# The query product moved from the second stage to the context in the first, in a two-stage fused transformer kernel

## The diff under test

In the second block (nx Wq Wk^T) ctx^T is regrouped as nx (Wq Wk^T ctx^T). The folded weights are formed the other way round (the operands of the setup product change places), and a new step of stage A, `keys`, multiplies them with the turned context `ctxT_a`: for each of two column halves two matmuls of 512 columns and a ScalarE copy into `ctx_q`, as many and as large as the two `query` steps of stage B that go. `match` multiplies `hB` with `ctx_q`. The DMA that copied the turned context goes, with the waits on it; the copy of the unturned context stays, and `evidence` now waits for it. `keys` uses PSUM bank 4 and stands among the units of the second attention; it also runs in the round without stage B, and in the last round with stage A. `BESIDE` is replaced.

```diff
-    for step, i in zip([("ln", 3), ("turn_next", 0), ("turn_next", 1), ("ctx_next", 0), ("ctx_next", 1)], at):
+    for step, i in zip([("keys", 0), ("keys", 1), ("ln", 3), ("turn_next", 0), ("turn_next", 1), ("ctx_next", 0), ("ctx_next", 1)], at):
...
-    + with_next(attention_steps(1), (12, 19, 22, 26, 29))
+    + with_next(attention_steps(1), (6, 9, 14, 21, 24, 28, 31))
...
-    + [("residual_b", 0), ("lnb", 4), ("turn_b", 4), ("query", 0), ("query", 1), ("match", 0), ("normalise", 0)]
+    + [("residual_b", 0), ("lnb", 4), ("turn_b", 4), ("match", 0), ("normalise", 0)]
...
-BESIDE = [1, 1, 0, 1, 0, 0, 2, 1, 0, 2, 1, 0, 2, 1, 0, 1, 2, 0, 3, 1, 0, 2, 1, 0, 0, 1, 3, 1, 0, 1, 0, 0, 1, 2,
-          1, 2, 2, 2, 3, 1, 2, 2, 1, 2, 3, 2, 2, 1, 2, 3, 3, 2, 1, 1, 1, 1, 0, 1, 0, 1, 2, 1, 0, 1, 3, 0, 0, 0,
-          0, 0, 0, 0]
+BESIDE = [1, 1, 0, 1, 0, 0, 2, 1, 1, 0, 2, 0, 0, 2, 0, 2, 2, 0, 2, 2, 1, 1, 1, 0, 0, 0, 3, 2, 0, 0, 1, 0, 1, 0,
+          1, 2, 3, 1, 4, 1, 3, 1, 1, 0, 0, 2, 0, 1, 2, 5, 0, 2, 1, 3, 1, 3, 2, 1, 0, 1, 1, 2, 0, 1, 0, 0, 3, 0,
+          0, 1, 0, 0, 0, 0]
...
-A_WITHIN = two("x3", "ctx3")
+A_WITHIN = two("kq", "x3", "ctx3")
...
-                    sp.dma_start(ctxT_b[:, :, :], ctxT_a[:, :, :]).then_inc(R["moved"], 16)
...
+                elif name == "keys":
+                    ps, f = fill_a(("kq", k))
+                    for kk in range(KC):
+                        last = mm(ps[:, :], w_query[:, kk, k * P:(k + 1) * P], ctxT_a[:, kk, :],
+                                  start=kk == 0, stop=kk == KC - 1)
+                    last.then_inc(f, 1)
...
-                elif name == "query":
-                    ps, f = fill_b(("query", k))
-                    if k == 0:
-                        has(use_b("x4", 0))
-                        has(use_b("x4", 1))
-                    for kk in range(KC):
-                        last = mm(ps[:, :], w_query[:, kk, k * P:(k + 1) * P], hB[:, kk, :],
-                                  start=kk == 0, stop=kk == KC - 1)
-                    last.then_inc(f, 1)
                 elif name == "match":
                     ps, f = fill_b(("match", 0))
-                    pe.wait_ge(R["moved"], 32 * now[0])
-                    has(use_b("query", 0))
-                    has(use_b("query", 1))
+                    for c in range(KC):
+                        has(use_b("x4", c))
+                        has(use_a("kq", c, now[0] - 1))
                     for b in range(G):
                         for kk in range(KC):
-                            last = mm(ps[:, b * P:(b + 1) * P], qs[:, kk, b * P:(b + 1) * P],
-                                      ctxT_b[:, kk, b * P:(b + 1) * P], start=kk == 0, stop=kk == KC - 1)
+                            last = mm(ps[:, b * P:(b + 1) * P], hB[:, kk, b * P:(b + 1) * P],
+                                      ctx_q[:, kk, b * P:(b + 1) * P], start=kk == 0, stop=kk == KC - 1)
                     last.then_inc(f, 1)
...
+                elif name == "keys":
+                    if now[0]:
+                        b, n = use_b("match", 0)
+                        act.wait_ge(filled[b], n + 1)
+                    copied(ctx_q[:, k, :], use_a("kq", k))
...
-                elif name == "query":
-                    copied(qs[:, k, :], use_b("query", k))
```

More of the change, by code:

```diff
@@ L147 @@
 A_BETWEEN = two("k2", "y1", "v2", "x2", "q2")
-A_WITHIN = two("x3", "ctx3")
+A_WITHIN = two("kq", "x3", "ctx3")
 A_AFTER = [("v3", 0), ("y2", 0), ("y2", 1), ("v3", 1)]
 A_USE = uses(A_BEFORE + A_BETWEEN + A_WITHIN + A_AFTER, (4, 5), {n: 4 for n in A_WITHIN})
-A_USE_LAST = uses(A_BEFORE + A_BETWEEN + two("y2"), (4, 5))
+A_USE_LAST = uses(A_BEFORE + A_BETWEEN + two("kq", "y2"), (4, 5), {n: 4 for n in two("kq")})
 FIRST_67 = 3
@@ L157 @@
     + [(n, m) for m in range(MC) for n in ("a", "b")]
-    + two("down", "x4", "query") + [("match", 0), ("weights", 0)] + two("evidence")
+    + two("down", "x4") + [("match", 0), ("weights", 0)] + two("evidence")
     + [("router", 0), ("router", 1)] + [("expert", j) for j in range(EC + 2)]
@@ L265, in program @@
         xnb = sb("xnb", [P, G, C])
-        qs = xnb[:, :, :].rearrange("p (k g) c -> p k (g c)", k=KC)
-        evT = qs
+        evT = xnb[:, :, :].rearrange("p (k g) c -> p k (g c)", k=KC)
         mix = xnb
@@ L277, in program @@
         ctx_b = sb("ctx_b", [P, G, C])
-        ctxT_b = sb("ctxT_b", [P, KC, T])
+        ctx_q = sb("ctx_q", [P, KC, T])
         ctxT_a = sb("ctxT_a", [P, KC, T])
@@ L483, in round_ @@
                     sp.dma_start(ctx_b[:, :, :], ctx_a[:, :, :]).then_inc(R["moved"], 16)
-                    sp.dma_start(ctxT_b[:, :, :], ctxT_a[:, :, :]).then_inc(R["moved"], 16)
                     if r + 1 < NG:
-                        sp.wait_ge(R["moved"], 32 * (r + 1))
+                        sp.wait_ge(R["moved"], 16 * (r + 1))
                         sp.dma_start(ctx_a[:, :, :], ctx_d[r + 1]).then_inc(R["loaded"], 16)
@@ L590, in setup_product @@
                         for jj in range(KC):
-                            last = mm(ps[:, kk * C:(kk + 1) * C], WqT[:, jj, kk * P:(kk + 1) * P], WkT[:, jj, :],
+                            last = mm(ps[:, kk * C:(kk + 1) * C], WkT[:, jj, kk * P:(kk + 1) * P], WqT[:, jj, :],
                                       start=jj == 0, stop=jj == KC - 1)
@@ L879, in step_b @@
                     ps, f = fill_b(("evidence", k))
+                    pe.wait_ge(R["moved"], 16 * now[0])
                     has(use_b("weights", 0))
@@ L1053, in step_a @@
                         copied(ctxT_a[:, c, :], use_a("ctx1", c))
+                elif name == "keys":
[3 more added lines that the diff above has]
+                    copied(ctx_q[:, k, :], use_a("kq", k))
                 elif name == "ctx_next":
-                    act.wait_ge(R["moved"], 32 * (now[0] + 1))
                     copied(ctxT_a[:, k, :], use_a("ctx3", k))
```

## What the kernel has to compute

```
x  = x + gate * self_attn(ln(x))
x  = x + gate * topk_cross_attn(ln(x), ctx)        # 16 heads, 16 best keys of each
x  = x + gate * swiglu(ln(x))
# second block
nx = layer_norm(x, gamma, beta)
scores   = (nx @ Wq) @ (ctx @ Wk).T / 16           # one head over 256 channels
evidence = softmax(scores) @ (ctx @ Wv)
combined = concat(nx, evidence, anchor)
...                                                # router, three experts, gate, output weights
out = x + sigmoid(gate) * (routed @ out_w + out_b)
```

## Baseline

| what | value |
|---|---|
| three timed runs, median (lowest to highest) | 3574.18 us (3568.3 to 3576.51) |
| profiled execution, own time; span of its trace | 3566.8 us; 3565.0 us |
| mean granted TensorE clock, share of full speed | 0.979 |
| busy in the span: PE matmuls / VectorE / ScalarE / GpSimd | 94% / 68% / 52% / 5% |
| chain that ended last, by engine | PE 77%, DVE 15%, ACT 4%, issue 2%, SPq 2% |
| `ctx_b` and `ctxT_b` copies, each 16 DMAs of 512 KB | 2.9 us and 3.6 us to landing |

### Profiler output for the unedited kernel

One profiled execution on the slowest core, in us unless ns is written; L12 is line 12 of the kernel. 1 busy time (PEld: TensorE's weight loads), 2 busy tenths in 40 slices (PEclk: granted clock), 3 DMA queues, 4 the chain that ended last, 5 costly groups with the idle time before them and its releaser, 6 DMA issues.

```text
span 3565.0 us, 55532 instructions
## 1 busy us (share of the span) xinstructions
PE 3362.9 (94%) x17868; PEld 2114.7 (59%) x17868; DVE 2418.3 (68%) x11464; ACT 1864.7 (52%) x5692; POOL 167.5 (5%) x272
## 2 busy tenths in 40 slices
PE   6779999999999999999999999999999999999979
PEld 4446665666656566665656666566666656666545
DVE  1575948668595876849577585867759486685932
ACT  3445555554555555465555545555455555545523
POOL 0000000000000000000000000000000000000000
PEclk7889999999999999999999999999999999999989
DMA  6001000010000101000010100001010000100000
GB/s 213 30 7 36 6 14 30 13 36 13 31 10 10 36 13 36 13 19 20 11 36 13 36 7 23 20 13 36 13 36 6 14 30 13 36 13 17 12 3 6
DMA packets 76256, 87.53 MB, mean 25 GB/s; under 512 B 13330, under 2 KB 68478, under 8 KB 75454
## 3 DMA queue, kind: packets, MB, share of 16 engines
q1 hardware_dynamic: 75966, 83.99, 7.0%
HBM read 58.61 MB, written 8.59 MB: 19 GB/s over the span
## 4 chain that ended last, share of the span: by engine, by line
PE 77%; DVE 15%; ACT 4%; issue 2%; SPq 2%; POOL 0%; DVEq 0%; POOLq 0%; ACTq 0%
PE bank L906 22%; PE bank L836 13%; PE bank L850 6%; PE bank L736 6%; PE score L687 6%; PE score L699 5%; PE bank L758 3%; PE bank L771 3%; PE bank L921 3%; PE bank L721 3%; DVE left L1235 3%; DVE left L1245 3%; DVE prob L1255 2%; DVE top L1232 2%; DVE top L1242 2%
## 5 line engine op out<-in xcount | busy, mean ns | idle before, releaser
L1033 ACT ACTIVATE prob<-score,neg_max 128x128 f32<-128x128 f32 x2048 | 654.3, 374 | 573.9 <-DVE neg_max L1238 506.3
L836 PE MATMUL bank<-hB,w_m 128*128 128x512 f32 x1024 | 472.1, 600 | 11.3 <-ACT hB L1017 9.7
L921 PE MATMUL bank<-w_e,hidden 128*128 128x256 f32 x1536 | 370.0, 388 | 31.7 <-DVE xnb L1406 31.7
L906 PE MATMUL bank<-hB,w_e 128*128 128x512 f32 x768 | 364.1, 596 | 0.0
L1048 ACT ACTIVATE probT<-score 128x1024 f32<-128x1024 f32 x256 | 262.7, 1026 | 192.5 <-PE score L699 192.5
L906 PE MATMUL bank<-xnb,w_e 128*128 128x512 f32 x768 | 362.5, 594 | 0.0
L1128 ACT ACTIVATE z<-bank,vectors 128x128 f32<-128x128 f32 x896 | 257.0, 380 | 172.6 <-PE bank L906 171.2
L1220 DVE TENSOR_REDUCE rowmax<-score 128x4 f32<-128x512 f32 x256 | 173.8, 679 | 230.7 <-PE score L687 229.3
L921 PEld LDWEIGHTS bank<-w_e,hidden 128*128 128x128 f32 x1536 | 282.0, 194 | 80.1 <-DVE xnb L1406 37.5
L699 PEld LDWEIGHTS score<-ident,prob 128*128 128x128 f32 x2048 | 240.0, 142 | 131.0 <-issue 68.8
L699 PE MATMUL score<-ident,prob 128*128 128x128 f32 x2048 | 271.8, 277 | 42.1 <-DVE prob L1255 39.8
(11 more groups left out here) (194 smaller groups left out, 4852.6 us busy)
## 6 DMA issues: line engine op xcount, KB each, us to landing
gate_of<-gates SPq DMA_DIRECT2D x48, 512.0 KB, 3.8
x_in<-in_x SPq DMA_DIRECT2D x16, 512.0 KB, 5.0
ctx_a<-in_ctx SPq DMA_DIRECT2D x16, 512.0 KB, 3.8
ctx_b<-ctx_a SPq DMA_DIRECT2D x16, 512.0 KB, 2.9
ctxT_b<-ctxT_a SPq DMA_DIRECT2D x16, 512.0 KB, 3.6
out<-xnb SPq DMA_DIRECT2D x64, 128.0 KB, 1.7
w_ada<-in_L_xcond_w_ada SPq DMA_DIRECT2D x1, 2304.0 KB, 8.4
w_m<-in_L_xcond_w_m SPq DMA_DIRECT2D x1, 2048.0 KB, 13.4
```

The costliest lines, as they stand in the source:

```text
L836: last = mm(ps[:, :], w_m1[:, kk, c0:c0 + P], hB[:, kk, :], start=kk == 0, stop=kk == KC - 1)
L906: last = mm(bank[b][:, :], w[:, k0 + kk, c0:c0 + P], source[:, kk, :], start=k0 + kk == 0, stop=k0 + kk == 2 * KC - 1)
L921: mm(o, hidden[:, j, k * P:(k + 1) * P], w, start=j == chunks[0], stop=False)
L1033: last = f_(prob[:, k % 2, j, :], score[:, k % 2, j, :], ACT.Exp, scale=float(D) ** -0.5, bias=neg_max[:, k % 2, j:j + 1], **kw)
```

## Measured

About level: a run takes 0.3% less time than it did.

The changed kernel takes 3561.02 us (median of 19 runs, 3558.46 to 3568.41) against 3574.89 us (19 runs, 3566.12 to 3577.51): a ratio of 0.997, 95% interval 0.9962 to 0.9977, or 8 to 14 us. The times of both kernels fall in two groups some 8 us apart, with 4 of the 19 runs of before and 10 of the 19 of the change in the lower one, so the medians differ by more (13.9 us) than either group does (about 8 us), and both traces are of the lower group: spans of 3565.0 us before, 3559.2 us after. The forecast was 3553 us, 21 us less: the direction held, and by the ratio (11 us) half of the size came.

The account below looks back on a forecast made before the run. TensorE was taken to bound the woven rounds. Terms of -32 - 17 + 26 - 7 + 3 = -27 us gave 3547 us, put at 3553 us for likely new small waits, range 3528 to 3578 us.

Parts of the forecast that it names:

- The two waits that were to go: Woven rounds: most of TensorE's 31.7 us wait for the mix's drain and 17 of 28.7 us before first-attention values go.
- The wait at the transposes: At turn_x, without the query matmuls, TensorE waits about 1.7 us for the normalised rows, 26 us over 15 rounds.
- The last round: In the last round the query matmuls and the copy behind them stand bare, so 7.3 us go.
- Round 0 and the DMA: Round 0 gains the keys, up to 3.6 us, where TensorE has idle time; nobody waited for the DMA copy.

## Afterwards

### Why the prediction had the direction right and the size wrong

**The main cause.** The changed kernel is only 0.3% faster (3574.89 to 3561.02 us by the medians, 3565.0 to 3559.2 us by the two traces) because what the new order of the steps gave, moving the eight query matmuls took back. They had stood for 3.44 us between the values of the second attention and the transposes of its layer-normed rows, and in that time VectorE finished the rows and emptied the bank that the transposes write to. Without them TensorE waits there 2.35 us in each of 15 rounds, 35.4 us more in all, and behind the wait the granted clock falls from 1.00 to about half in 12 rounds, which costs 20 us more. With both, the 15 rounds that weave the two stages take 3158.2 us before and 3158.2 us after; what is left between the traces comes from the last round.

**The two waits that were to go: right.** The prediction took some 32 us from TensorE's wait for VectorE to drain the mix of the experts, and 17 us from its wait for the probabilities' copy ahead of the values that end the first attention. The wait for the mix (31.7 us) vanished and the other fell by 16.7 us (28.7 to 12.0). The order does it alone: with only the new table, and the query matmuls left in place, both waits fell by as much and the kernel took 3541 us, less than with the whole change.

**The wait at the transposes: the step that failed.** The prediction put it at 1.7 us a round, 26 us, reading when the normalised rows were ready. The wait came where it was foreseen, but the term was mis-sized twice; in all it came to about 55 us (35.4 of wait and 20 of clock).

- It looked at one of the two things that the transposes wait for. They write into the PSUM banks that the value product filled, and VectorE empties those only after the rows: 0.81 us after them in the trace. The query matmuls had covered that as well. With the first of these copies moved ahead of the rows, into VectorE's own wait for GpSimd, the wait fell from 2.35 to 1.61 us, which is the 1.7 of the prediction. The kernel took 3536 us, 25 us under the change: 15 x 0.74 = 11 us of it is the shorter wait, and the rest goes with the clock, which stayed up behind it.
- It priced the wait by its length alone. Behind it `match` takes 3.45 us where 1.95 is its time at full clock. With two products that nobody reads (about 1.7 us) put into the wait and its end unmoved, the clock stayed at 1.00 and the kernel took 3544.9 us, 16 us less by the medians and 20 us less in the woven rounds. The Trainium skill, "TensorE: Matmul & The Clock Gate", section "What's actually happening", says that a monitor of how busy the engine has recently been gates its clock between 1.2 and 2.4 GHz, and that it runs freely and does not start anew with the kernel. The trace agrees on the two levels, 1.00 and about one half in neighbouring stretches; that 3 of 15 rounds with the same wait went unharmed fits a monitor that is not in step with the kernel, but no run here tests that.

The trace of before held a warning that the prediction passed over: behind the mix's 2.1 us waits the clock fell to half in 8 of 15 rounds. It cost little there, 0.4 to 0.7 us a round: the part of a round from the turning of the second block's rows to its end took 136.84 to 137.12 us instead of 136.42 to 136.49. The trace shows what hid the rest: in the rounds at full clock TensorE waits another 1.04 us for VectorE's probabilities some 12 us behind the mix, and in the 8 rounds at half clock that wait is gone. Behind the new wait nothing gives way so: the wait for the probabilities is 0.7 to 1.2 us there with and without the half clock, and TensorE pays 1.6 us (138.0 instead of 136.4 us).

**The sum of that part of the round.** Over the 15 rounds, mix -31.7, transposes +35.4, clock +20.3, and before's own clock losses -4 make +20 us; the traces show +17.8. The wait for VectorE's probabilities, 6.6 us longer in these rounds, is no further term: it is the wait that the half clock behind the mix had hidden, and is reckoned in the -4. Some 2 us stay unaccounted for.

**The last round: right, a little less.** 7.3 us were forecast and 5.6 came, because `match` moved forward into the low clock that the query product had run in (0.50 of full speed while it runs): 3.76 us instead of 2.02.

**Round 0 and the DMA: right.** Round 0 took the eight matmuls at no cost that the traces show, against 3 us allowed: a wait of 3.61 us for VectorE's probabilities, in which TensorE stood before at 165.3 us, is gone, and the first woven round begins at 249.72 instead of 249.97 us. The dropped 512 KB copy, 3.6 us to landing, had been waited for by no compute engine. The prediction said by nobody; the DMA queue itself waited for it, 46.4 us in 15 rounds, before it loaded the next context.

**The product and the table together.** The regrouped product under the old table took 3624 us, 1.4% more than before; the table alone gained 0.9%, the two together 0.3%. So it is the table that earns, and it earns more in company, by 1.4 - 0.9 - (-0.3) = 0.8%: alone it leaves 19.9 us of waits for the experts' copies, and these are gone where the moved matmuls stand among the experts. What makes up the rest of the 0.8% stays open.

### What to carry to other kernels

Before work is moved out of a chain, look at what else it covered: list every condition of the step behind it, the buffer it writes as well as the data it reads, and take the latest. An idle stretch of TensorE costs its length and may cost granted clock behind it as well (here 1.6 us behind a wait of 2.35 us); so read the clock column of the stretch behind each wait. Where a wait must stay, a filler that ends before it does, or a drain moved into another engine's wait, can be worth more than the change itself (16 and 25 us on top of it here, against 8 to 14 for the change).

### What the runs showed of the hardware

- A wait of 2.35 us on TensorE was followed by a granted clock of about one half in 12 of 15 rounds of the changed kernel, and in 13 of 15 with the regrouped product under the old table. The waits for the mix, 2.1 to 2.35 us (1.25 us in the last round), were followed by one in 8 of 15 rounds before, and in 1 of 15 with the regrouped product under the old table. Behind waits of 1.61 us and of 0.65 us at the place of the first no woven round showed one. There is one trace of each kernel, so where the border lies stays open.
- A product of f32 with 512 columns runs as two instructions here: five of them took 4.30 us, 0.43 us an instruction at full clock.
- Before the first woven round, where instructions are the same or nearly so, the traces differ by up to 9 us (249.7 to 258.7 us). It goes with TensorE's granted clock: it was at half for 92 to 99 us before the first woven round in the four traces that begin it at 249.7 to 250.0 us, and for 109, 113 and 116 us in those that begin it at 254.6, 256.9 and 258.7 us. What sets off the longer half-clock time stays open.
